# Layer 2 of a graph network: one tile in every fourth batch fetched row by row by SyncE

### What is the reference?

```python
def rgcn_conv(x, src, dst, etype, W, root, bias):
    msg = x[src]
    seg = dst * r + etype
    sums = jax.ops.segment_sum(msg, seg, num_segments=n * r)
    cnt = jax.ops.segment_sum(jnp.ones(...), seg, num_segments=n * r)
    h = (sums / jnp.maximum(cnt, 1.0)[:, None]).reshape(n, r, -1)
    return jnp.einsum('nrf,rfo->no', h, W) + x @ root + bias
u = relu(rgcn_conv(x, ..., W1, root1, b1))
u = relu(rgcn_conv(u, ..., W2, root2, b2))
return rgcn_conv(u, ..., W3, root3, b3)
```

### What does the change do?

In batches 3, 7, 11, ... of a round GpSimd gathers 13 tiles and leaves the last one to SyncE. SyncE reads that tile's row numbers from a new SBUF table, 16 to a register load, and issues one plain load of one row (512 B) for each of its 128 edges. It spreads them over four batches: 32 rows ahead of each wait for a batch's gathers. Before the first of the four it waits until the slot is free, and in the fourth it also waits for the single rows to land. The table of row numbers is a copy that GpSimd makes once in layer 1. The helper `some_offsets` (a register load of `n` numbers) was there before.

```diff
+EVERY = 4
+ONE_LOAD = 16
...
+            pool.wait_ge(S["slots_in0"].sem, S["slots_in0"].n + 128)
+            nc.gpsimd.tensor_copy(K["row_numbers"][0:QT, :, :], K["tile_ids"][0:QT, :, :, 3])
...
+        def by_rows(g):
+            return g % EVERY == EVERY - 1
...
         @block.sync
...
                 for g in range(2 * gathers):
-                    turns = l * (2 * gathers // RING) + g // RING + 1
-                    sp.wait_ge(ring[g % RING].sem, 16 * BG * turns)
+                    mine = g // EVERY * EVERY + EVERY - 1
+                    if g % EVERY == 0 and runs_done(mine):
+                        sp.wait_ge(S["summed"].sem, S["summed"].n + n * l + runs_done(mine))
+                    t, part = mine * BG + BG - 1, P // EVERY
+                    numbers = K["row_numbers"][t % QT:t % QT + 1, t // QT, :]
+                    for e0 in range(g % EVERY * part, (g % EVERY + 1) * part, ONE_LOAD):
+                        at = some_offsets(sp, numbers, e0, ONE_LOAD, NW * P * R - 1)
+                        for u in range(ONE_LOAD):
+                            sp.dma_start(rows[e0 + u:e0 + u + 1, t % SLOTS, :], table[ds(at[u], 1), :]).then_inc(single.sem, 16)
+                    sp.wait_ge(ring[g % RING].sem, ring_count(l, g))
+                    if by_rows(g):
+                        sp.wait_ge(single.sem, 16 * P * (g // EVERY + 1))
                     sp.sem_inc(S["landed"].sem, 1)
...
-                        for u in range(g * BG, (g + 1) * BG):
+                        for u in range(g * BG, (g + 1) * BG - by_rows(h * gathers + g)):
                             to, t = (h * HT + u) % SLOTS, h * HT + u
                             nc.gpsimd.indirect_dma_start(rows[:, to, :], None, table,
```

More of the change, by code:

```diff
@@ L40 @@
 SLOTS = RING * BG
+EVERY = 4
+ONE_LOAD = 16
 GROUPS_T = [(0, 4), (4, 8), (8, 11), (11, 14)]
 assert HT % SLOTS == 0 and HT % (MRING * BG) == 0 and HT % 4 == 0 and HP % 4 == 0 and QP <= P
-assert HP - HT == 2 * BG and NW - 1 <= 2 * BG
+assert HP - HT == 2 * BG and NW - 1 <= 2 * BG and HT // BG % EVERY == 0
 PS_, LS = P, -(-E // P)
@@ L147 @@
     "ring6": "in its seventh",
+    "single0": "rows that SP loads one by one, layer 2's first round",
+    "single1": "second",
+    "single2": "third",
     "landed": "batches of rows that are there, in their order, layer 2",
@@ L1964, in stage_rgcn, with ring_count, runs_done @@
         late = K["late_loads"]
+        def by_rows(g):
+            return g % EVERY == EVERY - 1
+        def ring_count(l, g):
+            return 16 * sum(BG - by_rows(i) for k in range(l + 1) for i in range(g % RING, 2 * gathers if k < l else g + 1, RING))
+        def runs_done(g):
+            h, k = g // gathers, g % gathers
+            return per_half * h + k - RING + 3 if k >= RING else min(gathers + k - RING + 3, per_half) if h else 0
         def bank_ready(eng, l, i):
@@ L1992, in _ @@
                         sp.dma_start(dst, src).then_inc(S["wide_in"].sem, 16)
+                for k in range(YR):
+                    sp.wait_ge(stored[k].sem, 16 * uses[k] * (l + 1))
+                single = S[f"single{l}"]
                 for g in range(2 * gathers):
-                    turns = l * (2 * gathers // RING) + g // RING + 1
-                    sp.wait_ge(ring[g % RING].sem, 16 * BG * turns)
+                    mine = g // EVERY * EVERY + EVERY - 1
[10 more added lines that the diff above has]
+                        sp.wait_ge(single.sem, 16 * P * (g // EVERY + 1))
                     sp.sem_inc(S["landed"].sem, 1)
@@ L2041, in _ @@
                     for g in range(gathers):
[L2043 to L2046, removed]
+                        done = runs_done(h * gathers + g)
                         if done:
@@ L2617, in build @@
         K["types"], K["weight"] = top.sb("edge_types", [P, T1]), top.sb("edge_weight", [P, T1])
+        K["row_numbers"] = top.sb("row_numbers", [QT, 8, P], I32)
         K["rel_rows"], K["dir_rows"] = top.sb("rel_rows", [P, 2 * HT], I32), top.sb("dir_rows", [P, 2 * HT], I32)
```

### What does the profiler show before the change?

One profiled execution on the slowest core, in us unless ns is written; L12 is line 12 of the kernel. 1 busy time (PEld: TensorE's weight loads), 2 busy tenths in 40 slices (PEclk: granted clock), 3 DMA queues, 4 the chain that ended last, 5 costly groups with the idle time before them and its releaser, 6 DMA issues. The chain is left out here.

```text
span 7421.5 us, 94690 instructions
## 1 busy us (share of the span) xinstructions
PE 4030.0 (54%) x24306; PEld 3495.6 (47%) x24307; DVE 3680.2 (50%) x8497; ACT 1023.7 (14%) x2073; POOL 4615.4 (62%) x4812
## 2 busy tenths in 40 slices
PE   1035854666658788587777833333633333555555
PEld 0023544555558577466676632323423333445554
DVE  8999886666668577734444322212322222323323
ACT  1000001222225433211111100000100000111111
POOL 4777776777750100067777477777477776677774
PEclk6555555666669799766666766666766666778778
DMA  2000003333357000121122311211311221222221
GB/s 71 10 2 2 2 4 81 104 109 105 106 135 238 21 0 0 39 90 52 52 52 52 103 52 52 52 52 52 105 52 52 52 52 48 69 57 57 55 57 45
DMA packets 422480, 443.50 MB, mean 60 GB/s; under 512 B 314091, under 2 KB 330052, under 8 KB 422144
## 3 DMA queue, kind: packets, MB, share of 16 engines
q0 software_dynamic: 152688, 264.85, 13.9%
q1 hardware_dynamic: 260756, 124.60, 6.2%
q10 hardware_dynamic: 8928, 52.83, 1.9%
HBM read 339.89 MB, written 108.40 MB: 60 GB/s over the span
## 5 line engine op out<-in xcount | busy, mean ns | idle before, releaser
L2052 POOL DMA_INDIRECT Y_rows<-scratch_Y,rel_rows x2352 | 2255.3, 959 | 914.7 <-issue 715.9
L2209 PE MATMUL acc<-Y_rows,onehot 128*128 x5040 | 983.4, 383 | 1407.5 <-SPq L1996 1295.5
L2209 PEld LDWEIGHTS acc<-Y_rows,onehot 128*128 128x128 f32 x5040 | 949.1, 294 | 1435.4 <-issue 1435.4
L2103 DVE TENSOR_SCALAR onehot<-col,loc,edge_weight 128x128 f32<-128x128 f32 x2520 | 667.6, 366 | 1485.9 <-PE acc L2209 1485.8
L2356 POOL DMA_INDIRECT T_rows<-scratch_T,dir_rows x784 | 756.1, 964 | 304.0 <-issue 246.1
L1384 POOL DMA_INDIRECT Q_rows<-scratch_Q,rows x806 | 764.2, 948 | 267.2 <-issue 225.6
L931 POOL DMA_INDIRECT scratch_rec<-scatter_recs,scatter_rows x782 | 773.1, 989 | 250.3 <-issue 231.4
L1536 PE MATMUL psum_h<-PN,onehotT 128*128 x1612 | 522.7, 465 | 404.8 <-ACT attr_termsT L1491 212.4
L1536 PEld LDWEIGHTS psum_h<-PN,onehotT 128*128 128x128 f32 x1612 | 424.0, 322 | 469.1 <-issue 432.2
L2465 PE MATMUL acc<-w1e_wide,attrT 112*128 112x128 f32 x1568 | 300.6, 348 | 363.9 <-DVE messages L2381 334.0
L2381 DVE TENSOR_TENSOR messages<-acc,T_rows 128x512 f32<-128x512 f32 x224 | 140.0, 625 | 627.8 <-DMA T_rows<-scratch_T,dir_rows 315.3
(11 more groups left out here) (478 smaller groups left out, 6639.1 us busy)
## 6 DMA issues: line engine op xcount, KB each, us to landing
scratch_c<-c_gamma ACTq DMA_DIRECT2D x62, 832.0 KB
c_in<-scratch_c SPq DMA_DIRECT2D x62, 832.0 KB, 4.5
scratch_Y<-Y_window SPq DMA_DIRECT2D x75, 512.0 KB, 2.6
Y_rows<-scratch_Y,rel_rows POOLq DMA_INDIRECT x2352, 2.5
slots<-scratch_rec SPq DMA_DIRECT2D x806, 2.0 KB
Q_rows<-scratch_Q,rows POOLq DMA_INDIRECT x806
T_rows<-scratch_T,dir_rows POOLq DMA_INDIRECT x784
scratch_rec<-scatter_recs,scatter_rows POOLq DMA_INDIRECT x782
```

The lines of the kernel that those rows point to most:

```text
L2052: nc.gpsimd.indirect_dma_start(rows[:, to, :], None, table, bass.IndirectOffsetOnAxis(ap=K["rel_rows"][:, t:t + 1], axis=0))\
L2103: made = nc.vector.tensor_scalar(oh[:, h, u, :], K["col"][:, 0:P], loc[:, t], K["weight"][:, t], ALU.is_equal, ALU.mult)
L2209: added = nc.tensor.matmul(ps[:, ds(win[u], P)], oh[:, h, u, :], rows_f[:, ds(at[u], F)], start=False, stop=True, skip_group_check=True)
```

### How long did it take before?

| what | value |
|---|---|
| time, median of 3 runs | 7426.22 us (7425.49 to 7426.62) |
| the profiled execution: its own time, its span | 7423.22 us, 7421.5 us |
| layer 2's gathers: first and last start | 3183.9 us, 6290.9 us |
| busy, 4700 to 4900 us (second round): POOL, PE, DVE, ACT | 151.56, 65.46, 49.21, 0.00 us |
| busy, 3900 to 4100 us (first round): POOL, PE, DVE, ACT | 151.85, 142.91, 82.51, 28.36 us |
| mean busy share of the DMA engines in either stretch | 0.20 |

### Faster or slower?

Change in run time: -0.84%.

The kernel takes 7364.84 us with the change (four runs, 7363.24 to 7367.49) against 7426.42 us before: a ratio of 0.9916 with a 95% interval of 0.9899 to 0.9933, so 61.6 us less, or between 50 and 75 us. The profiled execution took 7363.24 us, with a span of 7361.5 us (7421.5 us before).

What follows compares the result with a forecast made beforehand. GpSimd's gathers were taken to bound layer 2. With 42 gathers off its chain and SyncE's loads free, 7426 - 53 = 7373 us was likeliest, range 7364 to 7440 us.

Steps and rivals of the forecast that it cites:

- SyncE keeps up: Layer 2, SyncE's queue: 32 row loads and two register loads take 16.1 us a batch, within GpSimd's 17.4 us, 1.3 us spare.
- the forecast's strongest way to a slower kernel: Layer 2: one-row loads cost as much as 128-row ones, 18.7 us a batch, about 7591 us; slower by over 0.2%: chance 0.21.
- The saving of 42 gathers at 1.263 us: Layer 2, GpSimd: 14 gathers a round leave its chain, 42 x 1.263 = 53.0 us saved in all.
- TensorE's sums stay off the path: Layer 2: TensorE's sums, which stood waiting on SyncE's signal for 1295.5 us, do not limit the kernel; no cost.
- GpSimd's waits for the three tables stay as they were: Layer 2, GpSimd: the other idle time ahead of the gathers, 198.8 us of waiting for the table, stays.
- The row copy in layer 1: Layer 1: the row copy stays off the path, adding nothing to the kernel's time.

### Why the direction came out right and the size near, and which steps failed

**The main cause.** GpSimd issues the gathers of layer 2, one for each tile of 128 edges, back to back, and taking 42 of 2352 off it is what shortened the kernel most. Two kernels that differ in little else than those 42 gathers, both with the row numbers' copy and SyncE's row loads, took 7407.97 us with them and 7364.84 us without: 43.1 us of the 61.6 us. About 16 us more came from a side effect that nobody had aimed at: the kernel before with only GpSimd's copy of the row numbers added took 7406.73 us against 7423.12 us. The two make 59.5 us; the rest is within the 5 us by which the kernel before differed from one set of runs to another.

**SyncE keeps up: right, with two errors that cancel.** The forecast put SyncE's loads at 16.1 us for a batch of 14 tiles, against 17.4 us for GpSimd's gathers. The trace has 16.4 against 17.3 us: a one-row load takes 225 ns (253 ns had been assumed) and is 0.406 us from the next (0.437 us), and a register load of 16 numbers adds 1.7 us (1.07 us had been assumed, from register loads of TensorE's queue). So the 32 loads were put 1.0 us too high and the two register loads 1.3 us too low. With the loads taken out altogether and the gathers still dropped the kernel took 7364.76 us, so the loads cost nothing. With four numbers to a register load SyncE needed 18.5 us a batch and the kernel took 7600.36 us. So the forecast's strongest way to a slower kernel, that SyncE's loads take longer than GpSimd's gathers and set the pace, was real: 2 us more a batch, and the change would have made the kernel slower.

**The saving of 42 gathers at 1.263 us, 53.0 us in full: right for two rounds of three.** 14 gathers make 17.7 us a round. Between the kernel with loads and all gathers and the kernel with the change, the second round became 19.4 us shorter (1049.7 to 1030.3) and the third 18.3 us (995.0 to 976.7), but the first only 6.6 us (1058.8 to 1052.2). The step that failed is the one by which TensorE's sums stay off the path, and with it the one by which GpSimd's waits for the three tables stay as they were: 198.8 us before, they came to 210.4 us, and the one after the first round grew from 70.93 to 83.48 us. In the first round TensorE also picks the edges' weights, and it was busy 142.91 of 200 us there before, against 65.46 us in the second. Its idle time ahead of its sums from 3200 to 4150 us, before and after (total us, times, longest):

```profile
PE acc L2209 <- issue: 76.4, 48, 1.8
PE acc L2209 <- SPq L1996: 23.5, 8, 4.2
```
```profile
PE acc L2237 <- issue: 89.2, 56, 1.8
```

Before, TensorE waited 8 times for the signal that a batch's rows have landed, 23.5 us in all; after the change it no longer waited for it. But the other 48 times it stood idle too, some 1.6 us each, without waiting for anything that the profile shows, and after the change it did so all 56 times. So of the 23.5 us only 10.7 us (99.9 - 89.2) could go, and the round became 10.9 us shorter (1063.1 to 1052.2), although 17.7 us had been taken off GpSimd and its other gathers had become some 6.5 us shorter in sum. The same long wait for the second table, 87.44 us, stands in the run with no loads by SyncE, so it is not SyncE that ends the round. That TensorE does is read from these waits; no run took work off TensorE there.

**The row copy in layer 1: wrong.** GpSimd's one copy of the row numbers was said to stay off the path, and its 2.0 us do. But with it in the program each gather of layer 2 takes 8 to 9 ns less, each gather of layer 3 13 ns less, and each scatter of layer 0 13 to 14 ns more, on average, while 806 gathers between those scatters and the copy keep their median of 944 ns. Layer 0 runs before the copy, so within one execution it is not something the copy leaves behind when it runs; it comes with the program as built, unless something lasts from one execution to the next. An equal space in SBUF alone (7422.18 us beside 7421.65) and the new semaphores alone (7424.26 us beside 7423.12) did nothing. Whether it is the cast, the wait ahead of it, or the place of the code behind them that matters was not tried, and the cause stays open.

So the forecast of 7373 us came near in part by luck, for reasons that cancel: about 10 us lost to TensorE in the first round, 16 us gained from the copy. The mechanism that it gave is worth 43.1 us and not 53.0 us; without the copy's side effect the change would have stood near 7381 us (an estimate, 7364.84 + 16.4).

On the idea itself: the Trainium skill, page "Perfetto Trace Analysis", section "DMA Optimizations", says that where descriptor generation is the bottleneck, spreading the DMAs over the engines that can issue them may help. The trace agrees: in 200 us of the second round before the change GpSimd was busy 151.56 us with gathers some 0.3 us apart, while the DMA engines stood at a busy share of 0.20. The Trainium skill, page "DMA: Bandwidth & Descriptors", section "Rules for kernel authors", says to merge many small transfers, since those under 64 KB are mostly overhead. The trace agrees as to the time of issuing: 128 rows of 512 B took 128 x 0.406 = 52 us of SyncE's time, register loads not counted, for a tile that GpSimd gathers in 1.25 us. It cost the kernel nothing because SyncE had that time to spare.

### What carries over to other kernels?

Work can be moved to an idle engine at fifty times its price (4 x 16.4 = 65.6 us a tile here, register loads included, for 1.25 us) if that engine's cost per batch stays below the pace; price it with the nearest instruction in the trace, on the engine that is to run it, and note that 2 us in 17 separate a gain from a loss. Before booking the saving for every round, look in each for the engine that is next in line: what can be gained there is its remaining wait, less the idle time that it shows even where it waits for nothing (10.7 us of 23.5 here). When instructions that a diff does not touch change their length, add the diff's smallest parts to the old kernel one at a time before the difference is booked to the idea.

### What did the runs show of the hardware that was not expected?

A wait and one cast of 98 x 1024 numbers (2.0 us) in GpSimd's program changed the mean length of three of its groups of indirect DMAs, 959 to 951 ns and 964 to 951 ns for gathers and 989 to 1003 ns for scatters, the last of which ran before it; a fourth, 806 gathers that also ran before it, kept its median of 944 ns; the kernel became 0.24% faster by it. A one-row load of 512 B at a register's row took SyncE 225 ns, where a load of 128 short rows at a register's place took 333 ns. 5376 of them beside the gathers did not lengthen those (950 ns with the loads, 951 ns without).
